# Weight loads paced in pieces, new instruction orders, and the last window finished by channel halves in a spiking AdaLN block

### What does this kernel compute?

```python
def step(S, inp):                      # delta rule, 16 heads of 16, one token after the other
    q_t, k_t, v_t, b_t = inp
    v_new = (v_t - einsum('bhd,bhdm->bhm', k_t, S)) * b_t[..., None]
    S = S + einsum('bhd,bhm->bhdm', k_t, v_new)
    return S, einsum('bhd,bhdm->bhm', q_t, S)

y = cond_lora(x, cond_8)               # x @ W_base.T + b + 2 * per-sequence LoRA mix of 8 experts
q, k, v = (silu(short_conv(y @ W.T, conv)) for each)   # 4 taps; q and k l2-normalised per head
beta = sigmoid(y @ Wb.T)
o = delta_rule(q, k, v, beta); o = rmsnorm_per_head(o) * o_norm_w
x = x + o @ Wo.T
w = einsum('bg,got->bot', cond_8, weight * mask)        # a weight matrix per sequence
z = einsum('bnt,bot->bno', x, w) + bias
h = relu(z @ W_fc.T) ** 2                               # 1024 hidden
d = h @ W_proj.T
x = x + spikes_of_5_steps(d) / 5                        # leaky membrane, threshold 1
```

### Which lines change?

The orders of TensorE, ScalarE, VectorE and GpSimd are replaced; in them the answers from a step's own tokens may stand behind the next step's queries (the flag that opens the PSUM bank moves to fit). The bulk loads are cut into pieces of 256 KB, of which a third is issued only when the first has landed; the first waits for the third chunk of x, and the output and feed-forward weights wait for the whole map. In the last window TensorE computes one channel half after the other in the second half of the sum, into two banks; VectorE counts the spikes of each half by itself, and each has its own store.

```diff
 FIRST_CONST = 108
 
 PE_ORDER = """
-    h 0@0, yb 0@1, yl 0, k0 0@2, k1 0@3, v0 0@4, h 1@0, beta 0@1, q1 0@2, h 2@3, yb 1@0, yl 1, gram 0@1, v1 0@4, k0 1@3,
-    k1 1@2, v1 1@0, beta 1@1, k_tok 0@4, v_tok 0@3, q0 0@1, yb 2@2, yl 2, k_tok 1@4, q1 1@0, gram 1@1, v0 1@3, score 0@1,
...
+    h 0@0, yb 0@1, yl 0, k0 0@2, k1 0@3, v0 0@4, beta 0@0, h 1@1, q1 0@2, h 2@3, h 3@1, yb 1@0, yl 1, gram 0@4, v1 0@3,
+    k1 1@2, k0 1@1, v1 1@0, k_tok 0@4, q0 0@3, q0 1@2, v_tok 0@1, q1 1@4, v0 1@0, beta 1@3, yb 2@1, yl 2, score 0@3,
+    gram 1@1, beta 2@0, k_tok 1@3, v1 2@1, k1 2@0, k0 2@2, q0 2@4, qn 0@3, v_tok 1@1, yb 3@2, yl 3, qn 1@0, solve 0,
...
-    spikes 6, spikes 7"""
...
+    spikes 6, last 0, last 1"""
...
-    inv0 0, length 0, inv1 0, inv2 0, inv3 0, length 1, output 0, inv0 1, inv1 1, inv2 1, inv3 1, root 0, mask 0, root 1,
...
+    length 0, inv0 0, inv1 0, inv2 0, inv3 0, length 1, inv0 1, inv1 1, inv2 1, root 0, inv3 1, output 0, mask 0, root 1,
...
+
+        def all_loaded(eng, loaded, loads):
+            for r in range(2):
+                eng.wait_ge(loaded[r], 16 * ((loads + 1 - r) // 2))
...
             sp.dma_start(xT[:, 2, :, :, :], x[:, 2, :, :, :]).then_inc(x_loaded[2], 16)
             sp.dma_start(xT[:, 3, :, :, :], x[:, 3, :, :, :]).then_inc(x_loaded[3], 16)
-            sp.dma_start(map_w, w_map).then_inc(map_loaded, 16)
-            sp.dma_start(maskT[:, :, :], mask_map).then_inc(map_loaded, 16)
-            sp.dma_start(WoT[:, :, :], w_o).then_inc(late_loaded, 16)
-            sp.dma_start(WfcT[:, :, :], w_fc).then_inc(late_loaded, 16)
-            sp.dma_start(WprojT[:, :, :], w_proj).then_inc(late_loaded, 16)
-            for g in range(NW):
+            def in_turn(dst, src, loaded, nth):
+                if nth >= 2:
+                    sp.wait_ge(loaded[nth % 2], 16 * (nth // 2))
+                sp.dma_start(dst, src).then_inc(loaded[nth % 2], 16)
+
+            sp.wait_ge(x_loaded[2], 16)
+            in_turn(maskT[:, :, :], mask_map, map_loaded, 0)
+            for j in range(MAP_LOADS - 1):
+                in_turn(region[:, j * PIECE:(j + 1) * PIECE], w_map[j], map_loaded, 1 + j)
+            all_loaded(sp, map_loaded, MAP_LOADS)
+            in_turn(WoT[:, :, :], w_o, late_loaded, 0)
+            fc_flat, proj_flat = WfcT[:, :, :].rearrange("p k f -> p (k f)"), WprojT[:, :, :].rearrange("p f c -> p (f c)")
+            for j in range(FC_LOADS):
+                in_turn(fc_flat[:, j * PIECE:(j + 1) * PIECE], w_fc[j], late_loaded, 1 + j)
+            for j in range(PROJ_LOADS):
+                in_turn(proj_flat[:, j * PIECE:(j + 1) * PIECE], w_proj[j], late_loaded, 1 + FC_LOADS + j)
+            for g in range(NW - 1):
                 sp.wait_ge(out_ready, g + 1)
                 sp.dma_start(out[g].rearrange("p a b t -> p (a b t)"), out_sb[:, g % 2, :]).then_inc(out_stored[g % 2], 16)
+            for a in range(CB):
+                sp.wait_ge(out_ready, NW + a)
+                sp.dma_start(out[NW - 1, :, a, :, :].rearrange("p b t -> p (b t)"), out_sb[:, (NW - 1) % 2, a * P:(a + 1) * P]
+                             ).then_inc(out_stored[(NW - 1) % 2], 16)
             for r in range(2):
-                sp.wait_ge(out_stored[r], 16 * (NW // 2))
+                sp.wait_ge(out_stored[r], 16 * (NW // 2 + r * (CB - 1)))
 
         @block.gpsimd
         def _(pool):
...
-                pool.wait_ge(map_loaded, 32)
+                all_loaded(pool, map_loaded, MAP_LOADS)
                 for a in range(CB):
...
             def scale_output(_):
-                pool.wait_ge(late_loaded, 48)
+                all_loaded(pool, late_loaded, 1 + FC_LOADS + PROJ_LOADS)
...
 
+            def count_spikes(spikes_of, g, here):
+                count = counts[:, g % 2, here]
+                n = tick(dve.tensor_scalar(count, spikes_of, edges[0], None, ALU.is_gt))
+                for e in edges[1:]:
+                    after(n)
+                    n = tick(dve.scalar_tensor_tensor(out=count, in0=spikes_of, scalar=e, in1=count,
+                                                      op0=ALU.is_gt, op1=ALU.add))
+                after(n)
+                return count.rearrange("p (x t) -> p x t", t=WIN)
...
-                    out=out_sb[:, g % 2, :].rearrange("p (x t) -> p x t", t=WIN), in0=count.rearrange("p (x t) -> p x t", t=WIN),
-                    scalar=1.0 / NUM_STEPS, in1=window(g).rearrange("p a b t -> p (a b) t"),
-                    op0=ALU.mult, op1=ALU.add).then_inc(out_ready, 1)
+                    out=out_sb[:, g % 2, :].rearrange("p (x t) -> p x t", t=WIN), in0=count, scalar=1.0 / NUM_STEPS,
+                    in1=window(g).rearrange("p a b t -> p (a b) t"), op0=ALU.mult, op1=ALU.add).then_inc(out_ready, 1)
+
+            def last_spikes(a):
+                g = NW - 1
+                here = slice(a * P, (a + 1) * P)
+                if a == 0:
+                    dve.wait_ge(out_ready, g - 1)
+                    wait_full(dve, ("drive", g))
+                    count = count_spikes(ring_bank(("drive", g))[:, 0:P], g, here)
+                    dve.wait_ge(out_stored[g % 2], 16 * (g // 2))
+                else:
+                    dve.wait_ge(last_full, 1)
+                    count = count_spikes(banks[:, STATE, 0:P], g, here)
...
                     for b in range(B):
                         at = (s % 2) * P + a * 64
                         last = pe.matmul(banks[rows_of(b), ANSWER, at:at + 64], q_par[:, c % 2, place(a, b, s % SC), :, :],
-                                         state[:, s % 2, a * B + b, :], start=(a == 0), stop=False, skip_group_check=True)
+                                         state[:, s % 2, a * B + b, :], start=(a == 0 and s % 2 == 0), stop=False, skip_group_check=True)
                 last.then_inc(from_state, 1)
 
...
                 name = ("drive", g)
                 pe.wait_ge(hid_ready[j], g + 1)
                 dst = ring_bank(name) if j else take(name)
-                for f in range(j * per, (j + 1) * per):
+                if g < NW - 1:
+                    for f in range(j * per, (j + 1) * per):
+                        for a in range(CB):
+                            last = pe.matmul(dst[:, a * P:(a + 1) * P], WprojT[:, f, a * P:(a + 1) * P], hid[:, g % 2, f, :],
+                                             start=(f == 0 and a == 0), stop=(f == FB - 1), skip_group_check=True)
+                    if j:
+                        filled(name, last)
+                else:
                     for a in range(CB):
-                        last = pe.matmul(dst[:, a * P:(a + 1) * P], WprojT[:, f, a * P:(a + 1) * P], hid[:, g % 2, f, :],
-                                         start=(f == 0 and a == 0), stop=(f == FB - 1), skip_group_check=True)
-                if j:
-                    filled(name, last)
+                        half = dst[:, 0:P] if a == 0 else banks[:, STATE, 0:P]
+                        for f in range(j * per, (j + 1) * per):
+                            last = pe.matmul(half, WprojT[:, f, a * P:(a + 1) * P], hid[:, g % 2, f, :],
+                                             start=(f == 0), stop=(f == FB - 1), skip_group_check=True)
+                        if j and a == 0:
+                            filled(name, last)
+                    if j:
+                        last.then_inc(last_full, 1)
 
             STEPS = {"h": rank_sums, "yb": base, "yl": lora, "beta": project_beta, "gram": grams,
...
 
+    def in_pieces(w):
+        return w.reshape(P, -1, 512).transpose(1, 0, 2)
...
         "w_o": a["L0_attn_Wo"].T.reshape(heads // 2, 2, dim, C).transpose(0, 2, 1, 3).reshape(P, 2, C),
-        "w_map": a["L0_cond2_weight"].reshape(groups, C // rows, rows, C).transpose(0, 2, 1, 3).reshape(P, C // rows, C),
+        "w_map": in_pieces(a["L0_cond2_weight"].reshape(groups, C // rows, rows, C).transpose(0, 2, 1, 3).reshape(P, -1)),
         "mask_map": split(a["L0_cond2_mask"]),
-        "w_fc": split(a["L0_ffn_W_fc"]),
-        "w_proj": split(a["L0_ffn_W_proj"]),
+        "w_fc": in_pieces(split(a["L0_ffn_W_fc"])),
+        "w_proj": in_pieces(split(a["L0_ffn_W_proj"])),
     }
     head_columns = [
         _np.concatenate([columns_of(a["L0_attn_conv_" + n]) for n in "kvq"], axis=1),
```

More of the change, by code:

```diff
@@ L30 @@
 PE_ORDER = """
-    h 0@0, yb 0@1, yl 0, k0 0@2, k1 0@3, v0 0@4, h 1@0, beta 0@1, q1 0@2, h 2@3, yb 1@0, yl 1, gram 0@1, v1 0@4, k0 1@3,
-    k1 1@2, v1 1@0, beta 1@1, k_tok 0@4, v_tok 0@3, q0 0@1, yb 2@2, yl 2, k_tok 1@4, q1 1@0, gram 1@1, v0 1@3, score 0@1,
-    q0 1@4, beta 2@2, k0 2@3, v1 2@2, qn 0@1, q1 2@0, v_tok 1@3, q0 2@1, k1 2@4, yb 3@2, solve 0, score 1@4, own 0, add 0,
-    h 3@0, v0 2@3, qn 1@0, qs 1, ks 1, yl 3, map 0@4, solve 1, v0 3@3, v1 3@1, add 1, own 1, beta 3@0, k1 3@2, ks 2, qs 2,
@@ L35 @@
[L35 to L44, removed]
@@ L45 @@
-    drive 5@0, own 15, z 6@4, fc1 5@3, fc1b 5, fc0 6@2, fc0b 6, fc1 6@1, oT 7@4, fc1b 6, x2 7@3, drive 6@2, z_tok 7@4,
```

(86 more changed lines are left out.)

### What does the profiler show before the change?

One profiled execution on the slowest core, in us unless ns is written; L12 is line 12 of the kernel. 1 busy time (PEld: TensorE's weight loads), 2 busy tenths in 40 slices (PEclk: granted clock), 3 DMA queues, 4 the chain that ended last, 5 costly groups with the idle time before them and its releaser, 6 DMA issues.

```text
span 205.1 us, 11313 instructions; the slowest of 8 cores (200.3 to 205.1 us)
## 1 busy us (share of the span) xinstructions
PE 191.2 (93%) x5140; PEld 163.0 (80%) x5140; DVE 118.1 (58%) x262; ACT 103.2 (50%) x203; POOL 108.6 (53%) x154
## 2 busy tenths in 40 slices
PE   7789988998999998999999999999999999999990
PEld 2558777777887887787888788989889989898990
DVE  0149793799967638873367633589233736250634
ACT  2049599679694298765426532242532232373240
POOL 8100399889888915998885798884041050000000
PEclk9999999999999999999999999999999999999998
DMA  5699960000000000000000000010000000000010
GB/s 115 161 318 296 318 245 6 5 5 3 6 3 3 3 6 3 3 6 3 3 8 30 3 6 3 3 32 3 29 6 3 29 3 8 29 0 3 0 51 26
DMA packets 3934, 9.18 MB, mean 45 GB/s; under 512 B 688, under 2 KB 2224, under 8 KB 3504
## 3 DMA queue, kind: packets, MB, share of 16 engines
q1 hardware_dynamic: 3312, 7.88, 12.5%
q10 hardware_dynamic: 576, 0.59, 1.0%
HBM read 7.42 MB, written 1.05 MB: 41 GB/s over the span
## 4 chain that ended last, share of the span: by engine, by line
PE 84%; DVE 6%; ACT 3%; DMA 3%; issue 3%; ACTq 0%
PE banks L1032 15%; PE banks L1044 15%; PE banks L849 9%; PE banks L875 9%; PE banks L971 5%; PE banks L927 5%; PE banks L990 4%; PE banks L1013 4%; PE banks L1002 4%; DVE acc L423 3%; DMA AsT<-w_as 3%; PE banks L942 3%; PE banks L910 2%; PE banks L957 2%; PE banks L824 2%
## 5 line engine op out<-in xcount | busy, mean ns | idle before, releaser
L423 DVE SCALAR_TENSOR_TENSOR acc<-banks,col,acc 128x256 f32<-128x256 f32 x72 | 34.2, 482 | 9.9 <-ACT acc L628 8.2
L1032 PE MATMUL banks<-zT,WfcT 128*128 128x128 f32 x256 | 32.9, 279 | 0.5 <-issue 0.5
L378 POOL TENSOR_TENSOR o_root<-o_var,cst 128x16 f32<-128x16 f32 x7 | 20.3, 2904 | 23.9 <-DVE o_var L539 12.4
L1044 PE MATMUL banks<-hid,WprojT 128*128 128x128 f32 x256 | 32.2, 279 | 0.0
L1032 PEld LDWEIGHTS banks<-zT,WfcT 128*128 128x128 f32 x256 | 30.1, 192 | 1.3 <-issue 0.5
L1044 PEld LDWEIGHTS banks<-hid,WprojT 128*128 128x128 f32 x256 | 29.8, 192 | 1.0 <-issue 0.4
L849 PE MATMUL banks<-yT,WqkvT 128*128 128x268 f32 x96 | 26.1, 404 | 0.9 <-ACT yT L616 0.9
L772 ACT ACTIVATE hid<-banks 128x512 f32<-128x512 f32 x16 | 9.5, 596 | 27.0 <-PE banks L1032 27.0
L297 POOL TENSOR_TENSOR lower<-lower,low_tmp 128x28 f32<-128x28 f32 (+6 forms) x56 | 20.7, 369 | 4.4
L356 POOL TENSOR_TENSOR length<-key_ss,cst 128x32 f32<-128x32 f32 x4 | 21.7, 5424 | 0.1
L295 POOL TENSOR_TENSOR low_tmp<-lower 128x28 f32<-128x28 f32 (+6 forms) x56 | 19.4, 346 | 4.2
(11 more groups left out here) (99 smaller groups left out, 324.0 us busy)
## 6 DMA issues: line engine op xcount, KB each, us to landing
region<-w_map SPq DMA_DIRECT2D x1, 2048.0 KB, 12.1
xT<-x SPq DMA_DIRECT2D x4, 256.0 KB, 6.0
WfcT<-w_fc SPq DMA_DIRECT2D x1, 1024.0 KB, 16.8
WprojT<-w_proj SPq DMA_DIRECT2D x1, 1024.0 KB, 18.6
out<-out_sb SPq DMA_DIRECT2D x8, 128.0 KB, 1.7
WqkvT<-w_qkv SPq DMA_DIRECT2D x3, 256.0 KB, 5.6
WbaseT<-w_base ACTq DMA_DIRECT2D x1, 256.0 KB, 6.3
maskT<-mask_map SPq DMA_DIRECT2D x1, 256.0 KB, 15.4
```

The costliest lines, as they stand in the source:

```text
L378: pool.tensor_tensor(o_root[:, w % 2, :], o_var[:, w % 2, :], const["neg_half"].broadcast_to([P, 2 * PAIRS]), ALU.pow).then_inc(root_ready ...
L423: ins = dve.scalar_tensor_tensor(out=part, in0=src[:, :, k:k + CHUNK], scalar=taps[:, n, a, k:k + 1], in1=part, op0=ALU.mult, op1=ALU.add)
L1032: last = pe.matmul(dst[:, f * P:(f + 1) * P], WfcT[:, k, at:at + P], zT[:, g % 2, k * P:(k + 1) * P], start=(k == 0), stop=(k == CB - 1), ...
L1044: last = pe.matmul(dst[:, a * P:(a + 1) * P], WprojT[:, f, a * P:(a + 1) * P], hid[:, g % 2, f, :], start=(f == 0 and a == 0), stop=(f == ...
```

### What were the times without the change?

| what | value |
|---|---|
| time, median of 3 runs | 206.92 us (206.59 to 222.23) |
| the profiled execution's own time | 207.19 us |
| its span, slowest core | 205.1 us |
| spans of the 8 cores | 200.3 to 205.1 us |
| TensorE busy | 191.2 us, 93% |
| VectorE, GpSimd, ScalarE busy | 118.1, 108.6, 103.2 us |
| TensorE's share of the chain that ended last | 84% |
| a 256 KB load of x, issue to landing | 6.0 us (median of 4) |
| the 2 MB load of the map weights | 12.1 us |
| the 1 MB loads | 16.8 and 18.6 us |

### What did the forecast say?

The prediction took TensorE as the bound, busy 191.2 of 205.1 us, so only idle time could be won: 0.9 (paced loads) + 0.5 (orders) + 0.2 (tail) = 1.6 us off 206.92, near 205.3 us, range 202.6 to 207.6.

### Faster or slower?

The edit cost 0.89% of the run time.

The time after is 210.31 us, median of 23 runs (208.18 to 221.89), against 210.04 us for the kernel before in 24 runs beside them; the medians hold disturbed runs, and the ratio of the undisturbed ones is 1.0089, 95% interval 1.0051 to 1.0128. The forecast was 205.3 us, range 202.6 to 207.6; it started from the 206.92 us of the kernel before, so as a ratio it was 0.992. The profiled execution took 210.37 us.

What follows compares the result with a forecast made beforehand.

Steps and rivals of the forecast that it cites:

- fill other gaps: TensorE's idle gaps outside the head's 1.25 us one: the new orders fill them, 0.5 us and no more.
- the one gap of 1.25 us at 30 us: TensorE from 30.02 us, waiting for nothing shown: code late behind a full queue; fewer bytes under way take off 0.9 us.
- TensorE's idle time as something that the change could only shorten: Whole kernel: no matrix product removed or added, so only idle time can be won, about 1.3 and 2.0 us in two stretches.
- The paced loads: Head of the kernel: fewer bytes under way let TensorE's code arrive sooner, about 0.9 us off.
- The last window by channel halves: Tail: first of two VectorE chains starts 0.9 us sooner; 3.4 less 0.9 is 2.5 against 2.7, winning 0.2 us.
- The way to end slower: Pieces last to about 70 us, GpSimd scales output weights late, TensorE idles some 3 us: 210 us; slower by over 2%: 0.05.
- The bound taken for it: Bulk loads, two pieces under way: 6.0 us per 256 KB, as for x before, makes 18 pieces last 54 us.

### Why was the prediction wrong?

**The main cause.** TensorE's instructions arrive in blocks, and it runs out of them at the edges, every 126 or 127 matmul records with their weight loads; in the new orders these edges fall worse than in the old ones. The new orders put alone into the kernel before took 1.0079 of its time (1.0037 to 1.0121), nearly all of the change's 1.0089, and TensorE's idle time from 20 to 180 us rose from 3.4 to 6.9 us (mean of 8 cores), with the matrix work unchanged. Of that, the time in which it waited for nothing that the profile shows went from 2.3 to 5.8 us and its waits for other engines from 0.7 to 0.8. The stops are tied to the count of instructions: 32 matmul records ahead of the first real product moved the first stop from the 3rd record of a projection back to the 36th of the key tokens ahead of it, and over the eleven kernels traced, 8 cores each, all 722 gaps of over 0.15 us after 20 us in which TensorE waited for nothing that the profile shows stand within four records of the same counts from the start (210, 337, 463, 588, 714 and so on), whatever the step there.

How the changed kernel's own loss divides is not settled. With its orders and its last window but the 256 KB pieces issued without waits, the kernel took 0.9999 of the time before (0.9942 to 1.0055) with 5.7 us of idle time. And the changed kernel has one TensorE wait more than the kernel with the orders alone; its later edges lie one instruction sooner, and a stop of 1.5 us at one of them is 0.2 us in it, though no run changes that wait alone, while the pacing adds 0.8 us between 37 and 52 us (2.58 us of idle time, and 1.79 without it).

**The step that failed** was that the new orders "fill other gaps" and bring 0.5 us. They did fill one: idle time from 20 to 37 us went from 0.92 to 0.11 us. But they run records slowly early and densely later: in core 1 of the changed kernel 222 matmul records fell between 20 and 30 us and 278 between 30 and 40, where the kernel before had 251 and 246. Then stops of 0.6 to 2.0 us stood between 37 and 52 us, two of them on seven of the eight cores. The prediction had read the one gap of 1.25 us at 30 us rightly, as code that comes late, and did not ask where the other edges would fall once the order changed. It took TensorE's idle time as something that the change could only shorten; that the denser stretch from 30 us on is what made these stops long is argued from the counts and not shown.

**The place of the edges weighs more than the order.** With 32 records of idle products ahead of the first real one (0.44 to 0.63 us of work, partly beside the wait for the first weights), the kernel before took 1.0284 of its own time, and with 64 it took 1.0561. The changed kernel took 1.0089 of the kernel before as it is, 218.95 us against 207.41 (1.056) in one run with 32, and with 64 its two fastest runs, 220.08 and 220.89 us, lie among the 219.58 to 221.93 us of the kernel before with 64. So the new orders are behind at two places and level at the third, and both lose more by the place than they differ by. Both orders are best at the place that they have; why every shift tried made them slower is open. That the new orders, with the loads of before, are slower at the place they have is shown; that they are in themselves too dense is not, with three places.

**The paced loads**: 0.9 us was forecast from the head, and the head gave 0.83 us (0.92 to 0.09 us of idle time from 20 to 37 us with the loads alone). It was given back later: 0.21, 0.19 and 0.39 us in the three stretches after, ratio 1.0009 (0.9977 to 1.0041). The pieces were under way until about 46 us instead of 31, and the code stops between 37 and 52 us rose from nothing to 0.58 us in that kernel; in the changed kernel the first stop there took 1.19 us on average, and 0.41 with the loads of before put back. From 52 to 95 us TensorE's waits for other engines, VectorE above all, rose from 0.12 to 0.67 us: what it gained ahead of them it lost waiting for them. VectorE is busy for 14.1 to 14.3 of the 15 us from 37 to 52 in the kernel before. The step that failed is that a gap taken out of the head was counted in full at the end. Whether pieces without pacing are better than either is not settled: that kernel measured 0.9999 (0.9942 to 1.0055).

**The last window by channel halves**: a gain of 0.2 us was forecast, from two chains of six VectorE instructions, 3.4 us together, less a start 0.9 us sooner. The comparisons took 0.291 us, not 0.282, and each issue adds 0.02 to 0.04 us, so the two chains took 3.75 us (202.82 to 206.57); VectorE started 0.79 us ahead of the last product's end. From that end to VectorE's the changed kernel needs 2.96 us, before 2.74. The last store is half as large and gives back about as much: span end less VectorE's end is 2.0 us after, 2.2 us before. The term was mis-sized by 0.4 us ahead of the store and is near zero in all.

**The way to end slower** that was named, pieces that last 54 us and hold up the scaling of the output weights, did not come: the pieces landed in 2.5 to 4.8 us each, the last was issued at 43.3 us, and the first map product at 66.8 us had no wait. The bound taken for it, 6.0 us per 256 KB, came from the head, where the loads queue behind each other.

### What carries over to other kernels?

When an engine issues thousands of short instructions, its code arrives in blocks, and a gap of "issue" inside a step is read by counting the records to the next one; here it was 126 or 127, or a multiple. An edit that changes the count ahead, even by idle products or by work taken away, moves all later edges; the five such edits here cost 2.7 to 5.6% of the kernel that they were made to, and one stop took 0.2 or 1.5 us as TensorE's stream held one wait more or less. So an order or an experiment is judged only beside the same kernel with a few shifts of the count, or its result is that of the place and not of the idea.

### What did the runs show of the hardware?

- A stop can cost more than its length. On core 0 of the changed kernel TensorE stopped for 1.92 us before 43.10, and the granted clock was 0.60 from 43 to 46 us, a mean over stretches at its two levels, 2.4 and 1.2 GHz (windows view: us, TensorE busy, clock, DMA share, GB/s):

```profile
40.00:43.00 3.00, 1.18 (x26) 1.00 0.42 115
43.00:46.00 3.00, 2.90 (x8) 0.60 0.19 68
46.00:52.00 6.00, 6.00 (x146) 0.92 0.02 5
```

  Core 0's busy time is 193.6 us where cores 4 and 5 have 190.4 and 190.5. Not every stop did this: core 6, the slowest, stopped for 1.67 us at 41.82 and for 1.41 at 48.01, and its clock is 1.00 from 40 to 52. In the changed kernel with 32 records ahead, a stop of 2.03 us on core 1, at 133.64, is followed by a clock of 0.87 and 0.84, and its busy time is 196.5 us where the changed kernel's core 1 has 190.9:

```profile
132.00:138.00 6.00, 3.97 (x156) 0.87 0.02 5
138.00:144.00 6.00, 6.00 (x158) 0.84 0.00 0
```

  Idle time alone (+4.9 us) does not make up that kernel's loss against the changed one (218.95 less 210.37 us); TensorE's busy time, mean of the 8 cores, rose from 191.3 to 194.4 us as well, of which 0.4 to 0.6 are the added products.

- One TensorE instruction can decide a stop. With the new orders, the edge in the key tokens of chunk 3 came after the step's 4th weight load in the two kernels whose TensorE stream holds 152 waits, and the stop was 0.18 and 0.20 us (mean of 8 cores); it came after the 5th in the two with 151, and the stop was 1.54 us in both, 1.36 or more on every core. The bulk loads had long landed. No run changes that wait alone.
- Leaving out 96 records of work made the changed kernel slower, 1.0363 of the kernel before against 1.0089.
- A 256 KB piece with one other under way landed in 2.8 us (median of 8), where the 2 MB load of before landed in 12.1 us; the whole of the bulk took from about 14 to 46 us in pieces, against 10 to 31 us at once.
